# A fused two-layer decoder: the thought stage with its mean from row sums, root and bias applied behind the up layer, and halves of 256 columns

### Which function is being tuned?

```python
x_norm = layer_norm(x, in_gamma, in_beta)
thought = x_norm[:, -1, :] @ agg_w + agg_b          # one row of 512 per sample
for _ in range(4):                                   # K_STEPS
    t = layer_norm(thought, pn_gamma, pn_beta)
    t = gelu(t @ d1_w + d1_b)                        # 512 -> 2048
    thought = thought + (t @ d2_w + d2_b)            # 2048 -> 512
broadcast = (thought @ bc_w + bc_b)[:, None, :]
gate = sigmoid(x @ gate_w + gate_b)
return layer_norm(x + gate * broadcast, out_gamma, out_beta)
```

```python
scale = clip(mean(abs(w), axis=-1), 1e-05)
ternary = clip(round(w / scale), -1, 1)              # w1: 2048 x 512, w2: 512 x 2048
```

### What does the change do?

- The mean of the new state comes from row sums that ScalarE accumulates as it copies the parts, through small matmuls beside those that add the parts, not from a matmul over the finished state.
- The up layer takes the centred state times gamma. The root (`rstd`) is multiplied in behind the up layer, on the turned result, together with a bias that holds d1_b and beta's product with d1: beta stands in a third column of the stationary operand, and its product is kept in step 1. The bias matmul of every step is gone. The GELU is applied after the turn, to 128 x 16 per half, not before it to 128 x 512.
- Up and down layers work in two halves of 256 columns with a PSUM bank each, and copies, turns and activations go half by half.
- The ternary weights are clipped as VectorE reads their transposes from PSUM; ScalarE reads none of them. The transposes of w2 stand ahead of the down layer, those of w1 behind it.
- The weight scales are spread over the partitions by a store to DRAM and two broadcast loads, not by diagonal matrices and matmuls; the diagonals are gone.
- The first state is picked from the transposed x2, not by sixteen matmuls of one column. The gate's matmuls are cut in halves of 256 columns and stand in the first norm and in steps 1 and 2. The gate's weights and two other inputs are loaded in the stage before, between d1 and d2.

```diff
-            for n in range(GROUPS):
-                sp.dma_start(early["d1b"][n * PAD:(n + 1) * PAD, :], dram["d1b"][n:n + 1, :].to_broadcast([PAD, D]))\
-                    .then_inc(early_in["d1b"], 16)
+            sp.dma_start(early["d1b"][:], dram["d1b"]).then_inc(early_in["d1b"], 16)
             sp.dma_start(d1[:], dram["d1"]).then_inc(d1_in, 16)
+            sp.dma_start(W["gate"][:], dram["gate"]).then_inc(second_in, 16)
+            sp.dma_start(W["columns1"][:], dram["columns1"]).then_inc(second_in, 16)
+            sp.dma_start(W["rows1"][:], dram["rows1"].to_broadcast([128, 4 * D])).then_inc(second_in, 16)
             sp.dma_start(d2[:], dram["d2"]).then_inc(d2_in, 16)
...
-        dg = sb("dg", [128, 5, 128])
...
+        ternary = []
+        for l in range(1, K_STEPS + 2):
+            if l > 1:
+                ternary += [(l, "before", 2, l - 2, 0, tw), (l, "before", 2, l - 2, 1, up0)]
+            if l <= K_STEPS:
+                ternary += [(l, "behind", 1, l - 1, 0, up1 if l == 1 else tw), (l, "behind", 1, l - 1, 1, turn1)]
...
+            for k in range(K_STEPS):
+                sp.wait_ge(quant.sem, quant.at(k, "clip"))
+                sp.dma_start(dram["scales"][k].rearrange("j p -> p j"), wscale[:, k, :], allow_slow_non_contiguous=True).then_inc(scales_out, 16)
...
+                sp.wait_ge(scales_out, 16 * (k + 1))
+                flat = dram["scales"][k].rearrange("j p -> (j p)").rearrange("(o n) -> o n", o=1)
+                sp.dma_start(W["s1"][:, k * 512:(k + 1) * 512], flat[:, 0:512].to_broadcast([128, 512])).then_inc(second_in, 16)
+                sp.dma_start(W["s2"][:, k * 128:(k + 1) * 128], flat[:, 512:640].to_broadcast([128, 128])).then_inc(second_in, 16)
...
+                for i in range(2):
+                    pe.wait_ge(parts_ready[i], l + 1)
+                    for c in range(2 * i, 2 * i + 2):
+                        mm = pe.matmul(sums[:, c * B:(c + 1) * B], parts[:, c * 128:(c + 1) * 128], pick[:], start=True, stop=True)
                 mm.then_inc(sum_full, 1)
...
+                for i in range(2):
+                    for c in range(NC):
+                        mm = pe.matmul(part[i][c * PAD:(c + 1) * PAD, 0:HALF], tT[:, c, :], matrix[:, c, of_half(i)],
+                                       start=True, stop=True)
+                    mm.then_inc(part_full[i], 1)
...
+            def turn_ternary(l, place):
+                for n, (_, _, which, k, m, dst) in groups(l, place):
+                    if dst is tw:
+                        pe.wait_ge(gate_kept, B)
+                    if n >= 2:
+                        pe.wait_ge(tw_read, n - 1)
+                    pe.wait_ge(low, 2 * k + which)
+                    rows = wb1[:].rearrange("p j n -> p (j n)") if which == 1 else wb2[:]
                     for j in range(8):
-                        mm = pe.transpose(tw[which][:].bitcast(BF16)[:, j * 128:(j + 1) * 128],
+                        mm = pe.transpose(dst[:].bitcast(BF16)[:, j * 128:(j + 1) * 128],
                                           rows[:, (8 * m + j) * 128:(8 * m + j + 1) * 128], identb[:])
                     mm.then_inc(tw_full, 1)
...
-                    mm = pe.matmul(sums[:, c * B + b:c * B + b + 1], x2[:, b, c * 128:(c + 1) * 128], ident[:, T - 1:T],
-                                   start=True, stop=True)
-            mm.then_inc(sum_full, 1)
...
+                    mm = pe.transpose(up[b][:, c * 128:(c + 1) * 128], x2[:, b, c * 128:(c + 1) * 128], ident[:])
                 mm.then_inc(x2_turned, 1)
...
             for l in range(1, K_STEPS + 1):
-                k = l - 1
-                normalise(l)
-                if l > 1:
...
+                sum_parts(l - 1)
+                for i in range(2):
+                    pe.wait_ge(chain.sem, chain.at(l - 1, f"picked{i}"))
+                    if l == 1:
+                        pe.wait_ge(fixed_ready, 1)
+                    mm = pe.matmul(means, mean_of[:], picked[:, i, :], start=(i == 0), stop=(i == 1))
+                mm.then_inc(mean_full, 1)
+                if l == 2:
+                    gate(2)
+                pe.wait_ge(chain.sem, chain.at(l - 1, "sq"))
+                pe.matmul(stats[:, NC * B:2 * NC * B], mean_of[:], sq[:], start=True, stop=True).then_inc(var_full, 1)
                 if l == 1:
                     pe.wait_ge(x2_kept, B)
...
-                pe.matmul(up_b[:], ident[:], d1b[:], start=True, stop=False, skip_group_check=True)
...
-                scales(k)
...
+                pe.wait_ge(chain.sem, chain.at(l - 1, "t"))
+                for i in range(2):
+                    if l == 2 and i == 1:
+                        pe.wait_ge(tw_read, 1)
+                    for c in range(NC):
+                        for n in range(GROUPS):
+                            mm = pe.matmul(up[i][n * PAD:(n + 1) * PAD, 0:HALF], tT[:, c, :],
+                                           d1[:, c, n * D + i * HALF:n * D + (i + 1) * HALF],
+                                           start=(c == 0), stop=(c == NC - 1), skip_group_check=True)
+                    mm.then_inc(up_full[i], 1)
...
+                for i in range(2):
+                    pe.wait_ge(h_ready[i], l)
+                    if i and l > 1:
+                        pe.wait_ge(tw_read, 4 * (l - 1) - 2)
+                    for j in range(2):
+                        mm = pe.transpose(turned[i][:, j * 128:(j + 1) * 128], h[:, (2 * i + j) * 128:(2 * i + j + 1) * 128], ident[:])
+                    mm.then_inc(turn_full[i], 1)
...
+                if l == 1:
+                    gate(3)
+                turn_ternary(l, "before")
...
+                for pair in range(2):
+                    pe.wait_ge(hT_ready[pair], l)
+                    for i in range(2):
+                        for j in (2 * pair, 2 * pair + 1):
+                            for n in range(GROUPS):
+                                mm = pe.matmul(part[i][n * PAD:(n + 1) * PAD, 0:HALF], hT[:, j, n, :], d2[:, 4 * n + j, of_half(i)],
+                                               start=(j == 0), stop=(j == 3), skip_group_check=True)
+                        if pair:
+                            mm.then_inc(part_full[i], 1)
+                if l == 1:
+                    gate(3)
+                turn_ternary(l, "behind")
+            sum_parts(K_STEPS)
+            turn_ternary(K_STEPS + 1, "before")
             pe.wait_ge(last_ready, 1)
             square(square_w, bc_in, K_STEPS + 1)
...
+            for i in range(2):
+                pe.wait_ge(parts_ready[i], K_STEPS + 2)
+            pe.wait_ge(tw_read, len(ternary))
+            pe.wait_ge(tables, 3)
+            for b in range(B):
+                pe.matmul(up[b][:], pick_half[:, b, :], parts[:], start=True, stop=True).then_inc(row_full, 1)
...
+            def keep_parts(l, summed=True):
+                for i in range(2):
+                    act.wait_ge(part_full[i], l + 1)
+                    if summed:
+                        if l:
+                            act.wait_ge(chain.sem, chain.at(l - 1, f"picked{i}"))
+                        act.activation(parts[:, of_half(i)], part[i][:, 0:HALF], ACT.Copy, accum_out=row_sum[:, i:i + 1])\
+                            .then_inc(parts_ready[i], 1)
...
-                act.activation(W["w2q"][:, 8 * m:8 * m + 8, k * 128:(k + 1) * 128],
-                               tw[1][:].bitcast(BF16).rearrange("p (c n) -> p c n", c=8), ACT.Copy).then_inc(tw_read2, 1)
...
+            sum1(0, range(4))
             keep_parts(0)
             for l in range(1, K_STEPS + 1):
...
+                sum2(l - 1)
+                for i in range(2):
+                    act.wait_ge(up_full[i], l)
+                    act.activation(h[:, of_half(i)], up[i][:, 0:HALF], ACT.Copy).then_inc(h_ready[i], 1)
+                for i in range(2):
+                    act.wait_ge(chain.sem, chain.at(l - 1, f"z{i}"))
+                    act.activation(hT[:].rearrange("p j n m -> p (j n) m")[:, chunks_of_half(i), 0:B], z[:, chunks_of_half(i), :],
+                                   ACT.Gelu).then_inc(hT_ready[i], 1)
                 if l < K_STEPS:
...
+                    sum1(l, range(4))
+                keep_parts(l, l < K_STEPS)
+            keep_parts(K_STEPS + 1, False)
...
-            def clip(k):
-                for n, tile in enumerate((wb1, wb2)):
-                    dve.wait_ge(low, 2 * k + n + 1)
-                    dve.tensor_scalar(tile[:], tile[:], 1.0, -1.0, ALU.min, ALU.max).then_inc(clipped, 1)
...
+            def round2(k):
+                dve.tensor_scalar(w2_rows[k % 2][:], w2_rows[k % 2][:], winv[:, k, 4:5], MAGIC, ALU.mult, ALU.add)\
+                    .then_inc(*quant.did("a4"))
+            def keep_ternary(l, place):
+                for n, (_, _, which, k, m, src) in groups(l, place):
+                    dve.wait_ge(tw_full, n + 1)
+                    tiles = src[:].bitcast(BF16)
+                    if which == 1:
```

(202 more changed lines are left out.)

196 lines of the change are left out of this document (75 added, 121 removed).

### Where does the old version spend its time?

One profiled execution on the slowest core, in us unless ns is written; L12 is line 12 of the kernel. 1 busy time (PEld: TensorE's weight loads), 2 busy tenths in 40 slices (PEclk: granted clock), 3 DMA queues, 4 the chain that ended last, 5 costly groups with the idle time before them and its releaser, 6 DMA issues. The chain is left out here.

```text
span 521.2 us, 5842 instructions; the slowest of 8 cores (510.3 to 521.2 us)
## 1 busy us (share of the span) xinstructions
PE 406.2 (78%) x2048; PEld 227.4 (44%) x2048; DVE 271.9 (52%) x553; ACT 183.9 (35%) x468; POOL 116.1 (22%) x187
## 2 busy tenths in 40 slices
PE   4787989898799999999966899896398993002654
PEld 3565757574244434433424244343296861001221
DVE  0144232333486656676622555654717227998774
ACT  2323222221275555565504554413106600301430
POOL 1102111111153333333310313232700006341001
PEclk9798889899899999999985699989599858555757
DMA  8991000000797000000009944000900000000001
GB/s 209 319 307 66 1 0 1 0 0 1 182 323 243 1 1 0 1 0 2 0 1 296 285 167 162 1 0 5 354 6 2 1 0 0 0 0 1 0 1 40
DMA packets 6572, 38.83 MB, mean 75 GB/s; under 512 B 1616, under 2 KB 1872, under 8 KB 3664
## 3 DMA queue, kind: packets, MB, share of 16 engines
q1 hardware_dynamic: 6544, 38.46, 23.3%
HBM read 37.94 MB, written 0.52 MB: 74 GB/s over the span
## 5 line engine op out<-in xcount | busy, mean ns | idle before, releaser
L737 POOL TENSOR_SCALAR px<-px,xinv 128x512 f32<-128x512 f32 x64 | 43.8, 692 | 79.9 <-DVE xinv L671 79.9
L666 DVE TENSOR_REDUCE xmax<-xs 128x1 f32<-128x512 f32 x64 | 41.2, 685 | 16.1 <-PE xs L577 16.0
L627 ACT ACTIVATE px<-xs,xmax 128x512 f32<-128x512 f32 x64 | 43.2, 685 | 3.3 <-DVE xmax L666 3.1
L585 PEld LDWEIGHTS xt<-identf,px 128*128 128x128 f32 x256 | 27.5, 141 | 24.1 <-issue 21.1
L577 PE MATMUL xs<-kx,qx 64*128 64x512 f32 x128 | 36.1, 641 | 0.0
L585 PE MATMUL xt<-identf,px 128*128 128x128 f32 x256 | 34.9, 279 | 0.0
L600 PE MATMUL xo<-pT,vx 128*64 128x512 f32 x128 | 34.1, 616 | 0.8 <-ACT oT L645 0.8
L620 ACT ACTIVATE pT<-xt 128x512 f32<-128x512 f32 x32 | 19.1, 597 | 42.7 <-PE xt L585 42.5
L457 POOL TENSOR_SCALAR pa<-pa,ainv 128x128 f32<-128x128 f32 x32 | 11.3, 372 | 91.4 <-DVE ainv L434 91.4
L271 PE MATMUL y<-wo,oaT 128*128 128x512 f32 x64 | 30.7, 624 | 0.8 <-DVE oaT L438 0.8
L361 ACT ACTIVATE pa<-pa,amax 128x128 f32<-128x128 f32 x32 | 12.4, 390 | 48.4 <-DVE amax L430 48.4
(11 more groups left out here) (294 smaller groups left out, 836.6 us busy)
## 6 DMA issues: line engine op xcount, KB each, us to landing
d<-dram_d_in SPq DMA_DIRECT2D x2, 4096.0 KB, 23.7
w_rows<-dram_w_in SPq DMA_DIRECT2D x8, 1024.0 KB, 9.4
wo<-dram_wo_in SPq DMA_DIRECT2D x1, 4096.0 KB, 31.4
wk<-dram_wk_in SPq DMA_DIRECT2D x2, 1024.0 KB, 12.6
wv<-dram_wv_in SPq DMA_DIRECT2D x2, 1024.0 KB, 16.1
wq<-dram_wq_in SPq DMA_DIRECT2D x1, 1536.0 KB, 11.4
early_square<-dram_agg_in SPq DMA_DIRECT2D x1, 1024.0 KB, 7.7
gate<-dram_gate_in SPq DMA_DIRECT2D x1, 1024.0 KB, 17.0
```

What stands on the lines that cost most here:

```text
L585: mm = pe.transpose(xt[e].t[:, m * 128:(m + 1) * 128], px[:, t % 4, e, m * 128:(m + 1) * 128], ident[:])
L627: act.activation(px[:, t % 4, e, :], bank.t[:], ACT.Exp, bias=xmax[:, t % 4, e:e + 1], accum_out=xsum[:, t % 4, e:e + 1]).then_inc(bank.dr ...
L666: dve.tensor_reduce(xmax[:, t % 4, e:e + 1], bank.t[:], X, ALU.max, negate=True).then_inc(x_max[e], 1)
L737: pool.tensor_scalar(px[:, n, e, :], px[:, n, e, :], xinv[:, n, e:e + 1], 1.0, ALU.mult, ALU.mult)\
```

### How long did it take before?

| what | value |
|---|---|
| median of 3 runs | 524.54 us (523.93 to 541.66) |
| the profiled execution | 523.07 us; span of its slowest core 521.2 us |
| spans of the 8 cores | 510.3 to 521.2 us, granted TensorE clock 0.858 to 0.878 |
| busy over the span | PE 78%, DVE 52%, PEld 44%, ACT 35%, POOL 22% |
| thought stage on that core | 271.7 to 361.9 us |
| the state `thT` is written at (DVE L1117, L1115) | 286.77, 304.9, 321.13, 337.37, 356.68 us |
| granted clock, 271.5 to 287 / 287 to 305 / 305 to 338 / 338 to 357 us | 0.50 / 0.79 / 1.00 / 0.91 |
| DMA busy share in the same stretches | 0.86 / 0.98 / 0.29 then 0.12 / 0.00 |

### What was expected?

The prediction took a serial chain of TensorE products and small operations between them to set the time, with DMA beside it. Gains of 12 + 2.5 + 3 - 1 = 16.5 us gave 508 us, range 501 to 515.

### Did it help?

New time over old: 1.0428, so slower.

The kernel became slower: 547.49 us (median of 4 runs, 543.5 to 565.38) against 533.1 us (4 runs, 523.93 to 545.42). The ratio is 1.0428, 95% interval 1.0372 to 1.0484. In some executions the cores of one die run at a lower granted clock and take some per cent longer; the ratios here leave these out, while the medians contain them: without them the changed kernel took 543.5 to 548.79 us and the old one 523.93 and 524.54. The forecast was 508 us.

What follows compares the result with a forecast made beforehand.

Steps and rivals of the forecast that it cites:

- the scale matmul (1.12 us): Behind the up layer: the matmul the GELU waited for is gone; with overlapped halves and added transposes, about 0.7 us less.
- the chain: From 271.7 to 361.9 us, TensorE's up and down products and small waiting operations between them set the time; DMA runs beside.
- The strongest way to the other side: Up and down products: 256-column sets, bound by weight loads, take as long as 512; 29 us added, about 537 us.
- the 0.4 us charged to each product: Up and down layers: halves double matmuls and weight loads, estimated at 0.4 us more per product, 0.8 a step.
- The rest of the sum: Over the thought stage: 12 us from four steps, 2.5 from the fourth's gate matmuls, 3 at the start, 1 back.
- start to first state: Last-token matmuls of 3.54 us go and the first parts no longer wait behind the sum of w2: 3 us together.
- step 3: One state-to-state step, 16.24 us before: net 3.0 us less, as in each of the four steps.
- step 4: Fourth step, 19.3 us before: besides the 3.0 us of each step, spreading its gate matmuls over earlier gaps gains 2.5.
- last state to end: End of the stage: VectorE must read the ternary tiles in PSUM before the broadcast matmuls, 1 us back.
- between the state and the up layer: Four VectorE operations and the end of a small matmul stay: about 1.3 us instead of 4.39, 3.1 less.
- between the layers: From up to first down matmul, 2.69 us before: no scale matmul, overlapped halves, sixteen transposes added; about 0.7 less.

### Why was the prediction wrong?

**The main cause.** The change stores the weight scales to DRAM, 640 elements of 4 bytes packed side by side per quarter, four times. While such a store is under way the DMA engines are held, the loads behind it come late, and compute engines stop as well. The same store added alone to the old kernel took it from 523.34 to 547.56 us, 24.2 us more. The changed kernel with one store of 5 rows of 512 bytes in its place, from a tile with a constant, took 509.45 us, against 543.5 to 548.79 with the packed store: there it costs 34 to 39 us, and why more than in the old kernel was not tested. On one core the load that waits for a store issued at 286.66 us went out 21.8 us later, 8.4 us with the store in rows, and for 12 us (343 to 355) no packet of any queue started.

**The step that failed.** The forecast took the scale matmul (1.12 us) off the path and gave its replacement, a store and two broadcast loads, no term: DMA was said to run beside the chain. That term, put at nothing, measured 24.2 us in the old kernel and 34 to 39 in the changed one. The DMA queue and its engines are shared. The 1 MB loads of weight rows took a median of 19.6 us to land in the changed kernel and 7.9 with the store in rows. In the old kernel with the store added, ScalarE waited 19.94 and 8.19 us for weight rows loaded behind it, and the GELU stands behind that in its list.

**How it stops the other engines.** In the changed kernel a series of up matmuls that contains no wait paused for 6.97 us, and ScalarE and VectorE paused elsewhere for 4.82 and 6.64 us, most of it after TensorE had ended what they read. Those of 6.97 and 6.64 us ended within 0.8 us of a store's landing, the one of 4.82 us when DMA packets, of which none had started from 295 to 300 us, started again. That the engines lacked instructions is an inference. Two things speak for it: the page has two DMA queues of the kind "instruction", and one 16 KB packet of these, started at 342.3 us, took 5.8 us on this core, where in the run with the store in rows none took over 1.4. But it had ended before the pause of 6.97 us began. The Trainium skill, "Runtime: NRT & Kernel Launch", section "Instruction fetch mechanics", says that each engine's sequencer streams its program in blocks through a DMA queue of its own; the trace agrees that such queues exist, and no run here isolates the refill.

**The clock takes a part of the loss.** Between the first state and the last, the changed kernel took 93.4 us, and 53.2 with the store in rows. For the same 712 matmuls TensorE was busy 62.5 us at a granted clock of 0.77 in the one, 50.6 us at 0.97 in the other: after the pauses it works at a lower clock. Some 12 of the 40 us are these longer matmuls, by this estimate, and the rest is waiting.

**What it is about the store.** Not the number of packets: with the same 640 elements moved to SBUF as well, the kernel with the store in rows took 508.89 and 509.44 us against 509.45, and 640 elements in DRAM with 64 bytes between them cost the old kernel 0.9 us (523.8 against 522.87). Not the number of bytes: 128 packed elements of 4 bytes cost 20.1 us (542.98 against 522.87). Not small writes as such: with 128 packed pieces of 20 bytes the changed kernel ran at 508.88 us. What costs is 4-byte writes packed next to one another in DRAM, sixteen to 64 bytes. That writes to the same few bytes hinder one another fits this and is not shown: 64 bytes was the only distance tried, why 20-byte pieces, about three to 64 bytes, escape was not tried, and in every run all eight cores stored.

The Trainium skill, "DMA: Bandwidth & Descriptors", section "Specifications", says that below 512 bytes a DMA engine does a read-modify-write. If that alone made the cost, the spaced 4-byte store and the 20-byte store should suffer too, and here they did not: the measurement decides. Its section "Why small descriptors are slow (HBM only)" exempts transfers between SBUF tiles; the run to SBUF agrees (508.89 and 509.44 us).

**The strongest way to the other side** was said to be halves of 256 columns taking as long as 512. They do not: 64 matmuls of 256 columns take 3.66 us where 32 of 512 took 3.64, so the 0.4 us charged to each product was not needed either. That way out was the wrong one.

**The rest of the sum held, in total partly by luck.** Stretches of the thought stage in us, each on the slowest core, for the old kernel, the changed one, and the changed one with the store in 5 rows:

| stretch | before | changed | 5 rows | forecast gain | gain with 5 rows |
|---|---|---|---|---|---|
| start to first state | 15.0 | 12.3 | 12.3 | 3 | 2.7 |
| step 1 | 18.1 | 23.3 | 14.4 | 3 | 3.7 |
| step 2 | 16.2 | 16.9 | 12.4 | 3 | 3.8 |
| step 3 | 16.24 | 22.1 | 12.35 | 3 | 3.9 |
| step 4 | 19.3 | 31.2 | 14.0 | 5.5 | 5.3 |
| last state to end | 5.3 | 8.6 | 8.4 | -1 | -3.1 |

Together 16.2 us where 16.5 were forecast. In step 3 with the store in rows, 1.4 us lie between the state and the up layer, where about 1.3 were forecast, and 1.8 between the layers, where 2.0 were: the mechanism was right there. The steps gave more, as halves cost nothing; the end gave back three times what was said: the last product stands behind sixteen ternary transposes, which in turn wait until VectorE has read earlier tiles. These two errors nearly cancel. The clock shares in two rows: in step 1 the up layer took 5.50 us before, at a granted clock of 0.79 over the step, and 3.66 at 1.00 with the store in rows; in step 4 it took 3.64 before and 5.35 with the store in rows. The whole kernel gained 13.9 us (523.34 to 509.45): in the profiled executions the stage starts 0.9 us later, and behind it the slowest core took 161.3 us against 159.3.

### What carries over to other kernels?

A transfer that nothing on the path waits for is not free: price what it does to the queues, the loads and perhaps the instruction supply behind it. Do not store 4-byte elements side by side into DRAM from many partitions to spread them; write longer pieces (20 bytes were enough here) or leave room between them (64 bytes were), and look in the DMA view at the time to landing and for stretches without packets. When a change bundles several parts, put the smallest one alone into the old kernel: here the store costs a little more there, 24.2 us, than the whole change lost.

### What did the runs show that was not expected?

- 128 packed 4-byte elements per store (20.1 us over four stores) cost nearly as much as 640 (24.2 us); 640 with 64 bytes between them cost 0.9 us. The medians from issue to landing were 15.2, 17.1 and 6.9 us, and 3.7 us for 128 pieces of 20 bytes.
- While such a store is under way, 12 us can pass in which no DMA packet starts on any queue. The view counts a packet where it starts, and one of 8 KB took up to 13.9 us, so a low DMA share does not mean that DMA is free.
- With four column groups, halving the moving columns from 512 to 256 and doubling the matmuls left a product's time at 3.66 us for 3.64.
